# Joining the first phase with the first experts, and a new order of work at the entry of the second attention

## The edit

The first phase and the first experts become one block: the experts' programs are now functions that run behind the first phase's on each engine, and the queries' features share the storage of the first norm's output. In the router, the line of batch 2's norm is made ahead of the residual of batch 3, the way back of batch 2 moves ahead, and that of batch 3 behind the ranks. The load of the scattered rows and their addition to `x` move into the second attention's block. There batch 0 is added, normed (half by ScalarE, half by VectorE), multiplied, split (its lowest part by VectorE) and written first, and its two first stages are loaded before batch 1 is written; the products of batch 2 come after the maxima of group 0 and those of batch 3 after the maxima of group 1; batch 3's lowest part and the weighted projection move into the groups.

```diff
--- before.py
+++ after.py
@@ -432,7 +432,7 @@
         h_t = buf("h_t", [P, B, T])
         qc, qs = q_buffers
         qr = buf("qr", [P, B, T])
-        q_feat = buf("q_feat", [P, B, T])
...
+        end_phase(sb)
+        sync, gpsimd, vector, scalar, tensor = experts_programs(nc, dram, sb, ps, 0, router, ctx)
...
+            sync(sp)
 
         @block.gpsimd
...
+            gpsimd(gp)
 
         @block.vector
...
             outputs(3)
             residual(2)
+            router.norm.lines(ve, 2)
             residual(3)
-            router.norm.lines(ve, 2)
             ve.wait_ge(small_in, 5 * 16)
             router.choose(ve, ch, 0)
...
             router.modulate(ac, 2)
             router.normalise(ac, 3)
+            router.rows_back(ac, 2)
             router.modulate(ac, 3)
-            router.rows_back(ac, 2)
             router.rows_back(ac, 3)
             router.weights(ac)
+            scalar(ac)
 
...
+            router.back(pe, 2)
             router.ranks(pe, 0)
             router.rows_t(pe, 3)
             router.logits(pe, 3)
-            router.back(pe, 2)
+            router.ranks(pe, 1)
             router.back(pe, 3)
-            router.ranks(pe, 1)
             router.slots(pe)
-
-
-def phase_experts(nc, dram, sb, ps, layer, router):
+            tensor(pe)
+
+
+def experts_programs(nc, dram, sb, ps, layer, router, ctx):
...
+    gate = buf("f_gate", [P, K, NT]) if layer else sb["gate0"]
...
+    sb["y_out"] = [(y_out[q], 16 * ((S - 1 - q) // YR + 1)) for q in range(YR)]
...
         areas = ((P, slice(0, 2)), (D // 2, slice(2, 3)))
+        back = [at[b][:].rearrange("p (i d) -> p i d", i=NI) for b in range(B)]
...
             sp.dma_start(mask[:], dram["amask"]).then_inc(lam_in, 16)
+            for landed, count in sb["y_out"]:
+                sp.wait_ge(landed, count)
+            for b in range(B):
+                sp.dma_start(back[b], dram["back_rows"][b * T:(b + 1) * T, :].rearrange("(p i) d -> p i d", i=NI)
+                             ).then_inc(back_in[b], 16)
 
             def write_part(b, n):
 
-                ready = (hi_ready, mid_ready, lo_ready)[n]
-                sp.wait_ge(ready, 2 * b + 1)
+                ready, of = (hi_ready, mid_ready, lo_ready)[n], b
+                if n == PARTS - 1:
+                    ready, of = (lo_ready, b - 1) if b else (lo0_ready, 0)
+                sp.wait_ge(ready, 2 * of + 1)
                 for half in range(2):
                     sp.dma_start(dram["q_parts"][b, n, :, :, :, half * 16:(half + 1) * 16, :].rearrange("d u g c t -> c d (u g) t"),
                                  part[b % 2][:, n, half, :].rearrange("f (u t) -> f u t", t=TG)).then_inc(parts_out[b], 16)
-                sp.wait_ge(ready, 2 * b + 2)
+                sp.wait_ge(ready, 2 * of + 2)
                 sp.dma_start(dram["k_parts"][b, n].rearrange("d u c t -> c d u t"), part[b % 2][0:D // 2, n, 2, :]
...
 
-            for b in range(2):
-                for n in range(PARTS):
-                    write_part(b, n)
-                stage(b)
+            for n in range(PARTS):
+                write_part(0, n)
+            stage(0)
+            stage(1)
             values(0)
+            for n in range(PARTS):
+                write_part(1, n)
             maxima_out(0)
             maxima_in(0)
             maxima_out(1)
             stage(2)
             for g in range(GROUPS):
+                if g + 1 < GROUPS:
+                    maxima_in(g + 1)
                 if g % 2 == 0 and g // 2 + RING - 1 < UNITS:
                     stage(g // 2 + RING - 1)
                 if g + 1 < GROUPS:
-                    maxima_in(g + 1)
                     values(g + 1)
                 if g + 2 < GROUPS:
                     maxima_out(g + 2)
...
                 norm.deviations(gp, b)
-            gp.wait_ge(w_in, 2 * 16)
-            for b in range(B - 1):
-                lowest(b)
+            lowest(1)
             cut_out(0)
             cut_out(1)
             split_maxima(0)
-            lowest(B - 1)
-            for b in range(B):
-                nc.gpsimd.tensor_tensor(wproj_b[:, b, :], wproj[:], gates[:, b, 1, 0, :], ALU.mult).then_inc(wproj_ready, 1)
+            lowest(2)
             split_maxima(1)
             for g in range(GROUPS):
                 causal(g, 0)
...
                     causal(g, kb)
+                if g == 1:
+                    lowest(B - 1)
+                if g == 2:
+                    gp.wait_ge(w_in, 2 * 16)
+                    for b in range(B):
+                        nc.gpsimd.tensor_tensor(wproj_b[:, b, :], wproj[:], gates[:, b, 1, 0, :], ALU.mult).then_inc(wproj_ready, 1)
                 if g >= KVH:
                     b, n = g // KVH - 1, g % KVH - NORM_AT - 3
...
             def remainders(b):
                 q = b % 2
-                if b >= 2:
-                    ve.wait_ge(lo_ready, 2 * (b - 1))
+                if b == 2:
+                    ve.wait_ge(lo0_ready, 2)
+                if b == 3:
+                    ve.wait_ge(lo_ready, 2)
                 for n, (rows, at_) in enumerate(areas):
                     ve.wait_ge(hi_ready, 2 * b + n + 1)
                     nc.vector.tensor_tensor(rest[q][0:rows, at_], PS[0:rows, 3 + at_.start:3 + at_.stop, :],
                                             part[q][0:rows, 0, at_], ALU.subtract).then_inc(rest_ready, 1)
+
+            def scaled_rows(b):
+
+                ve.wait_ge(back_in[b], 16)
+                for i in range(NI):
+                    t = b * NI + i
+                    ch.step(nc.vector.scalar_tensor_tensor(moved[b][:, i, :], back[b][:, i, :], sb["gate0"][:, 0, t:t + 1],
+                                                           gates[:, b, 0, 1, :], ALU.mult, ALU.mult))
+
+            def added(b):
+
+                ch.wait()
+                xb = x_sb[:, b * NI:(b + 1) * NI, :]
+                nc.vector.tensor_tensor(xb, xb, moved[b], ALU.add).then_inc(moved_ready, 1)
+                ve.wait_ge(moved_ready, b + 1)
+                norm.variances(ch, b)
+
+            def shared_rows():
+
+                for t in (2, 3):
+                    last = nc.vector.tensor_scalar(xn[:, t, :], x_sb[:, t, :], norm.mv[:, t, 0:1], norm.rstd[:, t:t + 1],
+                                                   ALU.subtract, ALU.mult)
+                last.then_inc(tail_ready, 1)
+
+            def lowest_first():
+
+                for n, (rows, at_) in enumerate(areas):
+                    ve.wait_ge(mid_ready, n + 1)
+                    nc.vector.tensor_tensor(part[0][0:rows, 2, at_], rest[0][0:rows, at_], part[0][0:rows, 1, at_],
+                                            ALU.subtract).then_inc(lo0_ready, 1)
 
             def coefficients():
...
                 nc.vector.tensor_tensor(at[b][rows, :], o_b[b % 2][rows, 0, :], o_b[b % 2][rows, 1, :], ALU.add).then_inc(at_ready, 1)
 
-            norm.variances(ch, 0)
-            norm.variances(ch, 1)
+            scaled_rows(0)
+            added(0)
+            scaled_rows(1)
             norm.lines(ve, 0)
-            norm.variances(ch, 2)
+            shared_rows()
+            added(1)
+            scaled_rows(2)
             norm.lines(ve, 1)
-            norm.variances(ch, 3)
+            added(2)
             norm.lines(ve, 2)
-            norm.lines(ve, 3)
             remainders(0)
-            remainders(1)
-            remainders(2)
+            lowest_first()
+            scaled_rows(3)
+            added(3)
             ve.wait_ge(lam_in, 2 * 16)
             ch.link(nc.vector.tensor_tensor(lprod[:], lams[:, 0:2, :], lams[:, 2:4, :], ALU.mult))
             nc.vector.tensor_reduce(lsum[:], lprod[:], AX.X, ALU.add).then_inc(lam_sum, 1)
             nc.vector.memset(one_row[:], 1.0).then_inc(lam_sum, 1)
+            norm.lines(ve, 3)
+            remainders(1)
             for a in range(NA):
                 maximum(0, a)
+            remainders(2)
+            for a in range(NA):
+                maximum(1, a)
             remainders(3)
             coefficients()
-            for a in range(NA):
-                maximum(1, a)
             def residual(b):
                 ve.wait_ge(z_mm, b + 1)
...
 
-            norm.normalise(ac, 0)
+            ac.wait_ge(norm.line_ready, 1)
+            for t in (0, 1):
+                last = nc.scalar.activation(xn[:, t, :], x_sb[:, t, :], ACT.Identity, scale=norm.rstd[:, t:t + 1],
+                                            bias=norm.line[:, t:t + 1])
+            last.then_inc(norm.xn_ready, 1)
+            rows_t(0)
             norm.normalise(ac, 1)
-            rows_t(0)
+            highest(0)
+            middle(0)
             rows_t(1)
             norm.normalise(ac, 2)
-            highest(0)
+            highest(1)
+            middle(1)
+            rows_t(2)
             norm.normalise(ac, 3)
-            middle(0)
-            highest(1)
-            rows_t(2)
-            middle(1)
-            highest(2)
```

(234 more changed lines are left out.)

341 lines of the change are left out of this document (90 added, 251 removed).

## What the kernel has to compute

```python
def attn0(h):                       # linear attention, 16 heads of 8
    q, k, v = split(h @ W_qkv); q, k = rope(q), rope(k)
    q, k = elu(q * SCALE) + 1, elu(k) + 1
    return (q @ (k.T @ v) / max(q @ k.sum(), 1e-6)) @ W_out
def moe0(h):                        # top 1 of 8 experts, relu, width 512
    p = softmax(h @ w_router); e = argmax(p)
    return p[e] * (relu(h @ w1[e] + b1[e]) @ w2[e] + b2[e])
def attn1(h):                       # 32 query heads and 8 key heads of 8, causal
    s = softmax(mask(q @ k.T / sqrt(8)))
    y = ((s[0::2] - lam * s[1::2]) @ v * (1 - LAMBDA_INIT)) @ Wproj
    return y.transpose(0, 2, 1).reshape(B, S, H) @ Wproj
def moe1(h):                        # top 2 of 8 experts, gated silu, width 448
    return sum(g[e] * ((silu(h @ w1[e].T) * (h @ w3[e].T)) @ w2[e].T) for e in top2)
x = x + ga0 * attn0(norm(x) * (1 + ca0) + sa0)
x = x + gb0 * moe0(norm(x) * (1 + cb0) + sb0)
x = x + ga1 * attn1(norm(x) * (1 + ca1) + sa1)
x = x + gb1 * moe1(norm(x) * (1 + cb1) + sb1)
```

## Baseline

| | before |
|---|---|
| median of three runs | 644.96 us (643.12 to 646.38) |
| the profiled execution | 643.2 us, span 641.4 us |
| PE busy | 513.7 us (80%) |
| DVE busy | 422.1 us (66%) |
| ACT busy | 335.7 us (52%) |
| POOL busy | 320.8 us (50%) |

### Profiler output for the unedited kernel

One profiled execution on the slowest core, in us unless ns is written; L12 is line 12 of the kernel. 1 busy time (PEld: TensorE's weight loads), 2 busy tenths in 40 slices (PEclk: granted clock), 3 DMA queues, 4 the chain that ended last, 5 costly groups with the idle time before them and its releaser, 6 DMA issues. The chain is left out here.

```text
span 641.4 us, 12683 instructions
## 1 busy us (share of the span) xinstructions
PE 513.7 (80%) x3814; PEld 349.8 (55%) x3814; DVE 422.1 (66%) x1650; ACT 335.7 (52%) x561; POOL 320.8 (50%) x481
## 2 busy tenths in 40 slices
PE   4977559970747999997999999999746199999970
PEld 2656449870323344543454444444445199999970
DVE  3775545446347979997899999993545745455436
ACT  5653325430752367775677777777434054444423
POOL 2541057772263356664468557754420267777630
PEclk9998569995687589998999999999955599999995
DMA  9300011123174445555544454332074011111205
GB/s 336 156 2 34 33 32 53 50 54 103 21 134 79 97 106 108 114 123 124 119 118 104 121 127 106 81 76 59 19 280 124 17 44 52 47 49 52 47 30 196
DMA packets 87899, 58.18 MB, mean 91 GB/s; under 512 B 72469, under 2 KB 73622, under 8 KB 85946
## 3 DMA queue, kind: packets, MB, share of 16 engines
q1 hardware_dynamic: 79258, 40.85, 25.5%
q0 software_dynamic: 3968, 8.13, 4.8%
q10 hardware_dynamic: 4608, 8.39, 3.7%
HBM read 37.72 MB, written 19.63 MB: 89 GB/s over the span
## 5 line engine op out<-in xcount | busy, mean ns | idle before, releaser
L1591 DVE CUSTOM_DVE_ANT_1 banks<-banks,a_mask 128x480 f32<-128x480 f32 (+14 forms) x480 | 190.0, 459 | 18.6 <-PE banks L1806 16.7
L1712 ACT ACTIVATE a_prob_<-banks 128x1024 f32<-128x1024 f32 x160 | 155.7, 1023 | 60.7 <-PE banks L1820 60.7
L1505 POOL TENSOR_SCALAR_AFFINE_SELECT a_prob_<-a_prob_ 128x512 f32<-128x512 f32 x128 | 81.0, 635 | 88.7 <-ACT a_prob_ L1712 88.6
L1806 PE MATMUL banks<-a_k_u_,a_q_u_ 72*128 72x512 bf16 (+15 forms) x512 | 109.2, 309 | 11.8 <-DMA a_k_u_<-scratch_k_parts 5.9
L1806 PEld LDWEIGHTS banks<-a_k_u_,a_q_u_ 72*128 72x128 bf16 x512 | 65.2, 149 | 81.8 <-DVE a_neg_max_ L1591 42.6
L1820 PE MATMUL banks<-a_q_u_,a_k_x_ 75*128 75x512 bf16 x320 | 102.2, 401 | 5.4 <-DMA a_q_u_<-scratch_m_rows 4.5
L1190 PE MATMUL banks<-f_hgt,f_w_now 128*112 128x128 f32 (+1 forms) x808 | 103.0, 279 | 0.4 <-DVE f_w_now L1013 0.3
L1190 PEld LDWEIGHTS banks<-f_hgt,f_w_now 128*112 128x112 f32 (+1 forms) x808 | 96.4, 185 | 1.3 <-DVE f_w_now L1013 0.8
L943 POOL DMA_INDIRECT f_hg<-scratch_h_rows,r_source x62 | 60.1, 970 | 71.6 <-DVE r_source L292 33.9
L1832 PE MATMUL banks<-a_prob_,a_v_g_ 128*32 128x512 f32 (+3 forms) x1024 | 86.0, 454 | 0.0
L949 POOL DMA_INDIRECT scratch_back_rows<-f_y,r_home x62 | 61.0, 984 | 35.3 <-DVE f_y L1039 26.5
(11 more groups left out here) (229 smaller groups left out, 633.6 us busy)
## 6 DMA issues: line engine op xcount, KB each, us to landing
a_q_u_<-scratch_q_parts SPq DMA_DIRECT2D x16, 576.0 KB
scratch_o_rows<-a_o_sb_ ACTq DMA_DIRECT2D x28, 256.0 KB, 2.6
w<-in_w SPq DMA_DIRECT2D x2, 2048.0 KB, 10.1
w<-in_w SPq DMA_DIRECT2D x2, 1792.0 KB, 10.1
scratch_q_parts<-a_part_ SPq DMA_DIRECT2D x24, 128.0 KB
a_k_u_<-scratch_k_parts SPq DMA_DIRECT2D x48, 48.0 KB
scratch_h_rows<-r_h SPq DMA_DIRECT2D x8, 256.0 KB, 2.0
f_back<-scratch_back_rows SPq DMA_DIRECT2D x4, 512.0 KB, 5.1
```

Source lines behind the costliest of these rows:

```text
L1505: nc.gpsimd.affine_select(out=block_p, in_=block_p, pattern=[[0, JH], [1, P]], compare_op=ALU.is_ge, fill=0.0, base=0, channel_multiplier= ...
L1591: last = nc.vector.tensor_tensor_reduce(out=found, in0=found, in1=mask[:, :, TG - 4 * (t + 1):], scale=-1.0, scalar=-MASKED, op0=ALU.add, ...
L1712: nc.scalar.activation(prob[g % 2][:, 2 * e:2 * e + 2].rearrange("p s j t c -> p (s j) t c"), PS[:, b0:b0 + 2, :].rearrange("p s (j c t) - ...
L1806: last = nc.tensor.matmul(PS[:, a % 3, off:off + width], queries[:, g % 2, :, t], k_u[r][:, :, g % 2 * TG:g % 2 * TG + 4 * (t + 1)], start ...
```

## Expected

No engine full where the change acts: a chain of short steps on five engines sets the time, within the groups TensorE and VectorE. 644.96 - 4 - 5.5 + 1 = 636.5 us, 8 times in 10 between 631.5 and 641.5.

## Measured

New time over old: 0.9719, so faster.

| | before | after |
|---|---|---|
| median | 645.67 us (4 runs, 643.12 to 648.41) | 627.58 us (4 runs, 626.51 to 628.68) |
| the profiled execution | 643.2 us, span 641.4 us | 627.27 us, span 625.5 us |
| TensorE's mean granted clock | 0.876 | 0.886 |

The ratio is 0.9719, with a 95% interval of 0.9674 to 0.9764: 18.1 us faster by the medians, where 8.5 had been forecast. Intervals compare only runs within 1.5% of the fastest of their kernel; medians are of all runs.

A forecast was written before the change was run, and what follows sets the result against it.

The forecast's parts named there:

- The router: On the way into the experts: batch 2's line comes about 3 us sooner, counted as 2.5 us gained.
- The join: First gather, behind the barrier between first phase and experts: without it, 1.4 of 1.6 us gained.
- The entry: Way into the second attention: first stage issued near 172 instead of 182.53, 10.5 us sooner; 5.5 left after give-back.
- The give-back: First groups of the attention: the gap of about 5 us between maxima comes twice, returning about half of 10.5 us.
- GpSimd's work in the groups: In the attention's groups: GpSimd's lowest part (3.2 us) and projection weights delay masks, costing perhaps 1 us.
- The way to slower: Groups stay at clock 0.69 longer: two more stretches cost 18 us, giving 654 us; slower by over 0.5% had chance 0.06.

## Afterwards

### Why the forecast had the direction right and less than half the gain

**The main cause.** The kernel took 627.58 us instead of 645.67, 18.1 us less, and 8.5 us had been forecast. Most of the unforeseen gain comes from two swapped calls in SyncE's loop: the 12 KB of the next group's maxima are now loaded ahead of the 720 KB of the next stage, not behind them. That swap alone in the old kernel took it from 645.19 to 635.61 us; the changed kernel without it took 633.26 to 645.54 us in ten runs (median 643.51) instead of 627.58; and with the maxima's load moved only ahead of the stage's transfers, but still behind the stage's waits, it took 627.57. So what mattered was the stage's 720 KB in front. For them the 12 KB were issued 2.9 us later (at 294.68, the stage's loads from 291.77 on), and then moved while the DMA engines were busy for 0.88 of the time (292.81 to 299.47). How much of the delay is order on the queue and how much is sharing the engines was not parted: a load of the maxima from another queue was not tried. The Trainium skill, in "DMA: Bandwidth & Descriptors", section "Queues, rings and completion order", says that all DMAs of SyncE use one row of rings and that each ring's descriptors are consumed in order; the trace agrees in so far as 6.05 us passed from the issue of the 12 KB behind a stage to TensorE's use of them.

**The step that failed.** The forecast added 2.5 us for the router's earlier line of batch 2, 1.4 for the barrier that the join of the first phase with the experts drops, and 5.5 for the new entry of the second attention, and took off 1 for GpSimd's work moved into the groups: in all 4 + 5.5 - 1 = 8.5 us. It gave the reordered loop over the groups no term, and no reason for that. Two windows of the old trace, 40 us each, held a sign:

```profile
240.00:280.00 40.00, 39.82 (x331) 19.73 (x330) 37.41 (x181) 30.83 (x35) 25.07 (x52) 1.00 0.55 118
280.00:320.00 40.00, 36.03 (x267) 16.87 (x269) 32.43 (x157) 25.59 (x29) 19.79 (x40) 0.91 0.54 117
```

TensorE was busy for 36.03 us in the second, at a clock of 0.91, and for 39.82 at 1.00 in the first. ScalarE's copies of the groups' outputs, one for each group, show what is behind it: one group of 13.32 us among neighbours of 7.06, with a wait of 3.83 us for the maxima's load in the middle of it.

**Why so short a wait costs so much.** In the run that kept only the join and the new entry, TensorE waited 1.82 and 1.71 us for the maxima, and the two groups from each wait on took 4.96 and 8.5 us longer than the same groups of the changed kernel. The granted clock, 1.00 before, was 0.75 and 0.78 on average in the group of the wait and 0.93 and 0.52 in the next: a drop to the 1.2 GHz level after an idle of under 2 us, and then a busy engine at half pace. The Trainium skill describes such a turn in "TensorE: Matmul & The Clock Gate", section "HAM oscillation — how this bites in real kernels": a wait for a DMA between short stretches of matmuls lets the array start the next one at half rate. The trace agrees on the half rate: in the old kernel 24 products took 1.50 us ahead of the wait and 2.79 after it. The waits in the page's example are longer, about 3 to 5 us; here 1.71 us was enough.

**The parts do not add up, and the forecast added them.** Join and entry together brought 0.2 us (644.99 against 645.19, ratio 0.9963 to 1.0039) while the maxima still came late, and 6.0 us once they came in time (633.6 against 627.58). The groups began 4.2 and 4.4 us sooner in the two cases (first output copy at 224.51 against 228.69, and at 219.61 against 224.03); with the old order the late loads ate it. All the parts that the forecast had priced, without the swap, took the kernel from 645.19 us to 643.51 by the median of all ten runs, and to 635.92 by the four within 1.5% of its fastest: 1.7 to 9.3 us, where 8.5 had been priced. Why the loads were late in more groups behind the faster entry was not tried.

**The router: right mechanism, mis-sized.** Making batch 2's line sooner was put at 2.5 us. Alone it brought the list of rows that the first gather needs at 78.55 instead of 82.92, 4.4 us, of which up to 0.9 stood ahead of any changed work, and 5.9 us of time. Nearly all of the 3.5 us that are left is the earlier start, as forecast: batch 2's transposition began at 62.33 instead of 66.40, and from there to the list it was 16.22 us instead of 16.52. Added to the swap, the same order gave 2.0 us by the medians; whether the two gains overlap stays open, since in the two profiled runs the groups began 5.7 us sooner and took no longer.

**The join: right in kind, half as large, and lost on the way.** Dropping the barrier was put at 1.4 us; the first gather came 1.06 us behind the list of rows instead of 1.81, 0.75 us. With the join and the new entry alone that was gone at the first addition of the experts' results to `x`, which came at 149.64 instead of 149.02: SyncE issued four small loads ahead of the scattered rows there, and the rows' load itself at 146.67 instead of 146.25.

**The entry: right in kind, a little smaller.** The first stage was expected 10.5 us sooner and the groups 5.5, with the join's 1.4 on top. In the run with join and entry alone it was 182.53 - 173.03 = 9.5 and 4.2 for both together. The give-back by the second gap between maxima was about as forecast, 4.2 us of the 5: in the changed kernel the first maxima lead by 13.38 us (176.65 against 190.03), and those of group 2, behind both gaps, by 9.19 (201.20 against 210.39).

**GpSimd's work in the groups** was put at 1 us and cost about 0.45: the group behind the moved lowest part of batch 3 took 7.51 us, where the next took 7.06.

**The way to slower did not come.** The half clock in the first groups lasted about 20 us before (208.60 to 228.69) and after (199.60 to 219.61). It is not closed, though: in the profiled run of the changed kernel with the maxima's load put back, the group from 220.00 took 12.58 us at a clock of 0.52, with no wait for the maxima ahead of it.

### What to carry to other kernels

Before costing a reorder, mark one instruction that comes once in each round of a steady loop and list the distances: a round that is twice as long as its neighbours hardly shows in an average over forty microseconds, and points to what a swap of two DMA issues can be worth. On one queue, issue the small load that the next round needs ahead of the large one that is needed rounds later. Count a wait of TensorE in the middle of a busy loop at more than its length (here 1.3 to 5 times), since the half clock outlasts it, and do not add the gains of parts that end in the same wait.

### What the runs showed of the hardware that was not expected

An idle of 1.71 us in a loop that was granted 1.00 was followed by a whole group of 12.58 us at 0.52, with TensorE busy all along; one of 1.82 us was followed by a group of 7.64 us at 0.93. Waits of about the same length thus cost 8.5 and 4.96 us. In the profiled run of the changed kernel with the maxima's load put back, waits of 1.61, 1.91 and 1.21 us cost 6.4, 2.5 and 1.8 us by the same count, so the length of the wait does not set its price. The changed kernel with the maxima's load put back behind the stage's spread from 633.26 to 645.54 us over ten runs, the changed kernel itself from 626.51 to 628.68 over four; that the clock's uneven price is the cause of that spread is likely, but was not shown.
